# Scan input of a Mamba kernel from two time halves on TensorE's rows, with two levels of accumulating DMA instead of three

## The edit

The 64 steps of a block are split into two halves of 32. Rows 0 to 63 of `ut` and `mv` hold the carried state of the first half and its inputs, rows 64 to 127 the inputs of the second half and its own carried state at rows 96 to 111. A unit's scan input becomes four products of 64 rows and 256 columns, in two pairs whose products lie on different row halves and write different PSUM banks. The second pair waits for the first; in units 0, 2, 3, 10, 13 and 14 another product that formerly stood behind the unit stands between the pairs. A product of 64 rows per block makes the state in the middle, with a copy on ScalarE. The step-size product is split likewise on rows 0 and 64. The third level of the accumulating DMA is left out, and TensorE adds four planes instead of two. In the stage of the experts, the first expert waits for its gathered tokens by pairs, lists are made later, and statistics of the norm are taken one group ahead of their use.

```diff
-LEFT = 2
+LEFT = 4
...
-            def v_unit(g, c, u):
...
-                for h in range(N // HN):
-                    if c or u >= 2:
-                        pe.wait_ge(s["scan_done"], 2 * NU * g + 2 * u - 3 + h)
-                    mm = pe.matmul(pv[u % 2][:, h * HN:(h + 1) * HN, :], ut[q][b][:, et * P:(et + 1) * P],
-                                   mv[q][b][:, h * HN:(h + 1) * HN, :], start=True, stop=True)
-                mm.then_inc(s["v_done"], 1)
+            def v_part(g, c, u, k, h):
...
+                rows, to = slice(k * SPAN, (k + 1) * SPAN), slice(h * HN, (h + 1) * HN)
+                return pe.matmul(pv[u % 2][:, to, k * HT:(k + 1) * HT], ut[q][b][rows, et * P:(et + 1) * P],
+                                 mv[q][b][rows, to, 0:HT], start=True, stop=True)
+
+            def v_first(g, c, u):
+                et, b = unit(u)
                 if et == 0:
-                    pe.wait_ge(s["proj_read"], job_u(g, c, b) + 1)
+                    if b < NB - 1:
+                        pe.wait_ge(s["proj_read"], job_u(g, c, b + 1) + 1)
+                    else:
+                        pe.wait_ge(s["mid_read"], g + 1)
                     pe.wait_ge(s["moving_done"], NB * g + b + 1)
+                if c or u >= 2:
+                    pe.wait_ge(s["scan_done"], 2 * NU * g + 2 * u - 2)
+                v_part(g, c, u, 0, 0)
+                v_part(g, c, u, 1, 1).then_inc(s["v_half_done"], 1)
+
+            def v_second(g, c, u):
+                pe.wait_ge(s["v_half_done"], NU * g + u + 1)
+                v_part(g, c, u, 0, 1)
+                v_part(g, c, u, 1, 0).then_inc(s["v_done"], 1)
...
+            halfway = [(0, "front", conv(3)),
+                       (2, "own", z_part(0)),
+                       (3, "own", z_part(1)),
+                       (10, "pre", x_part(0)),
+                       (13, "pre", x_part(1)),
+                       (14, "pre", conv(0))]
...
                 for u in range(NU):
-                    v_unit(g, c, u)
+                    v_first(g, c, u)
+                    for f in amid.get(u, []):
+                        f()
+                    v_second(g, c, u)
                     for f in table.get(u, []):
                         f()
...
             def u_block(b):
...
+                        if b:
+                            mm = pe.matmul(flat[slot][MID_ROW:MID_ROW + N, :], mv[q][b - 1][0:SPAN, :, HT - 1],
+                                           ut[q][b - 1][0:SPAN, :], start=True, stop=True)
...
+            def mid_state(g, c):
...
+                pe.wait_ge(s["moving_done"], NB * (g + 1))
+                pe.wait_ge(s["proj_read"], job_u(g, c, NB - 1) + 1)
+                pe.matmul(flat[slot][MID_ROW:MID_ROW + N, :], mv[q][NB - 1][0:SPAN, :, HT - 1],
+                          ut[q][NB - 1][0:SPAN, :], start=True, stop=True).then_inc(s["mid_done"], 1)
...
             def dt_proj(g, c):
...
-                for i in range(2):
-                    slot = ring(job_dt(g, i), job_dt(0, i))
-                    for e in range(2):
-                        m = (2 * i + e) * P
-                        mm = pe.matmul(pp[slot][:, e, :], w_dt[:, m:m + P], dbc[:],
-                                       start=True, stop=True)
-                    mm.then_inc(s["proj_done"], 1)
+                slots_ = [ring(job_dt(g, i), job_dt(0, i)) for i in range(2)]
+                for e in range(2):
+                    for i in range(2):
+                        m, r = (2 * i + e) * P, i * DT_ROW
+                        mm = pe.matmul(pp[slots_[i]][:, e, :].rearrange("p (b t) -> p b t", b=NB), w_dt[r:r + ROWS, m:m + P], dbc[r:r + ROWS, :, TIME_ROW:KU],
+                                       start=True, stop=True)
+                        if e == 1:
+                            mm.then_inc(s["proj_done"], 1)
...
-                    bT = pD[0:BT, b * DBC + B_ROW:b * DBC + B_ROW + N]
-                    dve.tensor_tensor(mv[q][b][0:BT, :, :],
+                    bT = pD[:, b * DBC + B_ROW:b * DBC + B_ROW + N]
+                    dve.tensor_tensor(mv[q][b][:],
...
-            items = [(1, "back", add_eighths(2)),
-                     (3, "back", add_quarters(3)),
-                     (5, "back", add_eighths(3)),
+            items = [(3, "back", add_quarters(3)),
                      (7, "own", add_quarters(0)),
-                     (9, "own", add_eighths(0)),
                      (11, "own", add_quarters(1)),
-                     (13, "own", add_eighths(1)),
                      (15, "own", add_quarters(2))]
...
             def hidden(e):
...
+                    if e == 0:
+                        pe.wait_ge(pair_in[j], 32)
...
             make_list(0)
-            make_list(1)
             for e in range(NX):
                 hidden(e)
-                if e == 0:
-                    make_list(2)
-                    make_list(3)
-                elif e + 3 < NX:
-                    make_list(e + 3)
+                if e + 1 < NX:
+                    make_list(e + 1)
                 result(e)
```

More of the change, by code:

```diff
@@ L45 @@
 TJ = TC // P
-KV = BT + 64
+HT = BT // 2
+SPAN = P // 2
+TIME_ROW, MID_ROW = 32, 96
+KU = TIME_ROW + BT
+EDGE = HT + 1
 HN = 8
@@ L49 @@
 DBC = 96
-B_ROW, C_ROW = 32, 64
+B_ROW, DT_ROW, C_ROW = 32, 64, 80
+PAD = 32
+ROWS = 32
 U_FLOOR = 2.0 ** -80
 JOBS = 14
-LEFT = 2
+LEFT = 4
 P_NORM = 0
@@ L152, in build_mamba @@
         ident = sb("ident", [P, P])
-        tri = sb("tri", [BT, BT])
+        tri = sb("tri", [P, EDGE])
         zcol = sb("zcol", [P, 1])
@@ L161, in build_mamba @@
         xnT = [sb(f"xnT{q}", [P, DK, TC]) for q in range(2)]
-        tmp1 = sb("tmp1", [P, ET * TC])
-        t1 = tmp1[:, :].rearrange("p (e t) -> p e t", e=ET)
+        tmp1 = sb("tmp1", [P, PAD + ET * TC])
+        t1 = tmp1[:, PAD:PAD + ET * TC].rearrange("p (e t) -> p e t", e=ET)
         tmp3 = sb("tmp3", [P, ET * (TC + TAPS - 1)])
@@ L172, in build_mamba @@
         dl = [sb(f"dl{q}", [P, ET, TC]) for q in range(2)]
-        dbc = sb("dbc", [DBC, TC])
-        mv = [[sb(f"mv{q}{b}", [KV, N, BT]) for b in range(NB)] for q in range(2)]
-        ut = [[sb(f"ut{q}{b}", [KV, E]) for b in range(NB)] for q in range(2)]
+        dbc = sb("dbc", [DBC, NB, P])
+        mv = [[sb(f"mv{q}{b}", [P, N, EDGE]) for b in range(NB)] for q in range(2)]
+        ut = [[sb(f"ut{q}{b}", [P, E]) for b in range(NB)] for q in range(2)]
         da = [sb(f"da{e}", [P, NB, N, BT]) for e in range(ET)]
@@ L380, in prologue @@
                 act.wait_ge(s["zeroed"], 1)
+                act.wait_ge(s["ident_loaded"], 16 * (1 + NL))
+                act.wait_ge(s["padded"], 2 * NB + 2)
+                for to in (0, MID_ROW):
+                    act.activation(dbc[B_ROW:B_ROW + N, :, to:to + N],
+                                   ident[B_ROW:B_ROW + N, B_ROW:B_ROW + N].rearrange("p (o n) -> p o n", o=1
+                                                                               ).broadcast_to([N, NB, N]),
+                                   ACT.Copy).then_inc(s["one_set"], 1)
             def set_diag(l):
@@ L505, in dbc_copy @@
                     act.wait_ge(s["c_stored"], 16 * g)
-                act.activation(dbc[:], flat[job_xp(0) % 2][0:DBC, 0:TC], ACT.Copy).then_inc(s["proj_read"], 1)
+                act.activation(dbc[:, :, TIME_ROW:KU], flat[job_xp(0) % 2][0:DBC, 0:TC].rearrange(
+                    "p (b t) -> p b t", b=NB), ACT.Copy).then_inc(s["proj_read"], 1)
             def softplus_in(g, c):
@@ L538, in f, with mid_copy @@
                     act.wait_ge(s["proj_done"], job_u(g, c, b) + 1)
-                    rows = BT if b == 0 and starts_layer(c) else BT + N
-                    act.activation(ut[q][b][0:rows, :], flat[j % 2][0:rows, :], ACT.Copy
-                                   ).then_inc(s["proj_read"], 1)
-                return f
+                    if b == 0 and starts_layer(c):
+                        act.activation(ut[q][b][TIME_ROW:SPAN, :], flat[j % 2][TIME_ROW:SPAN, :], ACT.Copy)
+                        i = act.activation(ut[q][b][SPAN:KU, :], flat[j % 2][SPAN:KU, :], ACT.Copy)
+                    else:
+                        i = act.activation(ut[q][b][0:KU, :], flat[j % 2][0:KU, :], ACT.Copy)
+                    if b:
+                        i = act.activation(ut[q][b - 1][MID_ROW:MID_ROW + N, :], flat[j % 2][MID_ROW:MID_ROW + N, :],
+                                           ACT.Copy)
+                    i.then_inc(s["proj_read"], 1)
+                return f
+            def mid_copy(g, c):
+                q, j = c % 2, job_u(0, c, NB - 1)
+                act.wait_ge(s["mid_done"], g + 1)
+                act.activation(ut[q][NB - 1][MID_ROW:MID_ROW + N, :], flat[j % 2][MID_ROW:MID_ROW + N, :], ACT.Copy
+                               ).then_inc(s["mid_read"], 1)
             def exps(et, n0, n1):
@@ L582, in front @@
                     ut_copy(b)(0, 0)
+                mid_copy(0, 0)
```

(97 more changed lines are left out.)

42 lines of the change are left out of this document (14 added, 28 removed).

## The computation

```python
def scan_fn(carry, inp):
    h, v = carry
    dA_t, mi_t, C_t = inp          # mi = delta * B * x
    v = BETA * v + mi_t            # BETA = 0.6
    h = dA_t * h + v
    y_t = jnp.einsum('ben,bn->be', h, C_t)
    return ((h, v), y_t)
```

```python
probs = softmax(x @ choice_w)                # 8 experts
G, I = top_k(swapaxes(probs, -1, -2), 1024)  # tokens of each expert
h = silu(x[I] @ w1); out = zeros.at[I].add(G * (h @ w2))
```

## The kernel as it stood

| what | before |
|---|---|
| time, median of 3 runs | 2654.08 us (2652.47 to 2656.54) |
| profiled execution's own time | 2656.64 us |
| its span | 2654.8 us |
| TensorE matmul (PE) busy | 2302.3 us, 87% |
| TensorE weight load (PEld) busy | 1378.0 us, 52% |
| VectorE (DVE) busy | 1989.9 us, 75% |
| ScalarE (ACT) busy | 1710.9 us, 64% |
| GpSimd (POOL) busy | 1921.3 us, 72% |
| TensorE records | 8040 |
| mean granted clock | 0.934 |

### One profiled run, no edit

How to read it: one execution, slowest core, us unless ns; L and a number is a source line. 1 busy time by engine, 2 the same in 40 slices (tenths; PEclk the granted TensorE clock), 3 DMA queues, 4 the chain that set the end, 5 groups by cost and what they waited for, 6 DMA issues and landing times. The chain is left out here.

```text
span 2654.8 us, 30769 instructions
## 1 busy us (share of the span) xinstructions
PE 2302.3 (87%) x8040; PEld 1378.0 (52%) x8040; DVE 1989.9 (75%) x3026; ACT 1710.9 (64%) x3950; POOL 1921.3 (72%) x1045
## 2 busy tenths in 40 slices
PE   6999999999999998999999999999999856239994
PEld 4455555555555555555555555555555436126662
DVE  1888888888888887888888888888888863762212
ACT  5777777777777777777777777777777624012223
POOL 1788888888888887888888888888888870036772
PEclk8999999999999999999999999999999875569997
DMA  5688888888888888889888888888888886214555
GB/s 171 113 158 157 154 157 156 156 155 156 157 154 157 154 159 153 159 157 165 156 157 157 155 157 155 156 156 155 156 155 155 151 135 210 90 32 95 98 103 149
DMA packets 294721, 390.23 MB, mean 147 GB/s; under 512 B 16864, under 2 KB 206560, under 8 KB 294560
## 3 DMA queue, kind: packets, MB, share of 16 engines
q0 software_dynamic: 215760, 257.98, 63.1%
q1 hardware_dynamic: 77280, 130.65, 15.2%
q10 hardware_dynamic: 1584, 0.54, 0.1%
HBM read 124.36 MB, written 34.08 MB: 60 GB/s over the span
## 5 line engine op out<-in xcount | busy, mean ns | idle before, releaser
L1039 POOL TENSOR_TENSOR da<-da,cb 128x1024 f32<-128x1024 f32 x512 | 1385.9, 2707 | 310.5 <-DVE first L942 183.1
L937 DVE TENSOR_TENSOR_SCAN da<-da,pv 128x512 f32<-128x512 f32 x1024 | 1193.9, 1207 | 17.7
L767 PE MATMUL pv<-mv,ut 128*128 128x512 f32 x2048 | 1020.1, 621 | 115.9 <-DVE da L937 115.9
L555 ACT ACTIVATE da<-dl,rate 128x256 f32<-128x256 f32 x2048 | 845.8, 495 | 34.9 <-PE pY L778 30.4
L767 PEld LDWEIGHTS pv<-mv,ut 128*128 128x128 f32 x2048 | 377.0, 194 | 510.2 <-DVE da L937 264.8
L931 DVE TENSOR_TENSOR pv<-pv,first 128x16 f32<-128x16 f32 x512 | 90.2, 176 | 246.0 <-PE pv L767 238.0
L662 PE MATMUL pp<-xnT,w_in 128*128 128x256 f32 x1024 | 253.5, 393 | 2.8 <-ACT xnT L448 2.8
L662 PEld LDWEIGHTS pp<-xnT,w_in 128*128 128x128 f32 x1024 | 205.9, 201 | 94.4 <-issue 68.0
L688 PE MATMUL pp<-tmp,wdiag 128*128 128x256 f32 x1024 | 239.6, 382 | 0.0
L1070 POOL DMA_DIRECT2D da<-da x128 | 214.6, 1677 | 30.3 <-DMA da<-da 29.3
L688 PEld LDWEIGHTS pp<-tmp,wdiag 128*128 128x128 f32 x1024 | 191.7, 190 | 76.9 <-issue 54.7
(11 more groups left out here) (153 smaller groups left out, 2625.6 us busy)
## 6 DMA issues: line engine op xcount, KB each, us to landing
da<-da POOLq DMA_DIRECT2D x128, 1024.0 KB, 8.5
cb<-c_rows SPq DMA_DIRECT2D x128, 512.0 KB, 5.9
da<-da POOLq DMA_DIRECT2D x128, 512.0 KB, 6.0
da<-da POOLq DMA_DIRECT2D x128, 256.0 KB, 6.9
xo<-seq SPq DMA_DIRECT2D x32, 256.0 KB, 4.4
seq<-xo SPq DMA_DIRECT2D x32, 256.0 KB, 2.2
w<-in_w SPq DMA_DIRECT2D x16, 512.0 KB, 5.5
x_in<-seq SPq DMA_DIRECT2D x31, 256.0 KB, 2.8
```

Source lines behind the costliest of these rows:

```text
L555: ins_ = act.activation(da[et][:, :, n, :], dl[q][:, et, :].rearrange("p (b t) -> p b t", b=NB), ACT.Exp, scale=rate[c // NC][:, et, n:n + 1])
L767: mm = pe.matmul(pv[u % 2][:, h * HN:(h + 1) * HN, :], ut[q][b][:, et * P:(et + 1) * P], mv[q][b][:, h * HN:(h + 1) * HN, :], start=True, ...
L937: dve.tensor_tensor_scan(a[:, to], a[:, to], v[:, to], 0.0, ALU.mult, ALU.add).then_inc(s["scan_done"], 1)
L1039: pool.tensor_tensor(h, h, cb[:, b, :], ALU.mult).then_inc(s["p_done"], 1)
```

## Timing with the edit

Slower: a run takes 5.8% more time than it did.

The changed kernel takes 2810.06 us (median of four runs, 2802.48 to 2811.36) against 2655.31 us (2652.47 to 2660.44). The ratio is 1.0575, with an interval of 1.0549 to 1.0600: slower by about 155 us.

The account below looks back on a forecast made before the run. The prediction took TensorE to bound the scan stage: 11 us a chunk saved on scan input, less added work, nets -4 us, over thirty-two chunks -130 us, plus a few us in the experts, giving 2525 us, range 2420 to 2750.

Parts of the forecast that it names:

- TensorE binds where the change acts: Scan stage: TensorE is the bound, busy 112 of 120 us, against VectorE 102 and GpSimd 98.
- The added work: TensorE, per chunk: four middle states cost 3.8 us, two more planes in each of four sums 3.8 us.
- The shorter step-size product: TensorE, per chunk: paired step-size products return 0.9 us.
- The saving: Scan input on TensorE: about 0.7 us saved a unit from 1.88 us, 11 us a chunk.
- the prediction's main case: Scan input: paired products on disjoint row halves run together, halving a unit's streaming from 1.88 to 0.94 us.
- the wait between the pairs: Scan input: the wait between the halves costs at least 0.15 us, a record's mean of 0.62 us over its pace.
- the net sum: TensorE over a whole chunk: nets -4 us, which over thirty-two chunks gives -130 us.
- its four terms: TensorE, per chunk: scan input saves 11 us, middle states add 3.8, sums add 3.8, step-size products return 0.9.
- VectorE's cheaper operands: VectorE: the moving-operand products, 1.2 us each, halve.
- GpSimd's lighter load: GpSimd: one accumulating level leaves it, though it doesn't set the end.
- The experts' part: Expert stage: a few us gained by its earlier start.
- The prediction's strongest case for a slower kernel: Scan input: records keep order, a unit costs 1.41 us and the wait, a chunk grows 3.5 us; slower had chance 0.30.

## Review

### Why the prediction was wrong

The main cause of the slowdown is work added to TensorE where TensorE has no idle time. Most of it lies in one stretch of each chunk, here called the binding stretch: from VectorE's add that opens unit 12 to the one that opens unit 1 of the next chunk. Leaving out the four products that make the state in the middle of a block brought 109.5 of the 155 us back, and the binding stretch went from 25.73 to 22.37 us. Letting TensorE add two planes instead of four in each sum brought 75.0 us, about half of it in that stretch and the rest ahead of units 5 and 10. Both together brought 174.7 us, which leaves a kernel 20 us faster than before (without the carried state of second halves in its result). Against this the row halves saved little where it counts.

Step by step:

- That TensorE binds where the change acts was right in the mean and wrong as a rule for the whole chunk. It binds without a gap in the binding stretch (busy 20.40 of 20.40 us before), and in smaller places near units 5 and 10. In the rest it waits for VectorE.
- The added work was sized rightly. The prediction had 3.8 us a chunk for the middle states and 3.8 us for the sums; in the trace they hold TensorE 3.87 us and 3.7 us more. The shorter step-size product returned 0.67 us, not 0.9.
- The saving was mis-sized. The prediction took a unit from 1.88 us to about 1.2 and counted 11 us a chunk. The 1.88 us was the length of the line in the timeline, tail included; by starts, a unit held TensorE 1.72 us before, and now 1.40 us, or about 1.27 as two parted pairs. Summed over a chunk, the scan input went from 29.6 to 22.4 us, 7.2 us instead of 11, slow stretches included.
- The overlap itself came out as the prediction's main case had it. Two records of a pair start 7 ns apart, and where neither a wait nor a change of shape comes between, the next two follow 0.216 us after the first: two in the time of one. With both products on the same rows a pair took 1.06 instead of 0.63 us, two records more, and the kernel 220.7 us more. What was too low is the rest of a unit's 1.40 us. The records alone take 0.86 us; changing between full height and row halves at both ends adds 0.20 us, a term that the prediction left out; and the wait between the pairs costs 0.34 us, where the prediction had at least 0.15. The neighbours pay as well: a full-height product of eight records holds TensorE 1.92 us between two pairs, against 1.73 before.
- The step that failed outright is the net sum: "TensorE nets -4 us a chunk", and so 130 us less. With the sizes just given its four terms come to -0.3 us, so some 4 of the 9.4 us between the forecast -4 and the measured +5.4 us a chunk are size. The rest is place: the sum credited savings wherever they fell. Of the 7.2 us, about 1.0 lies in the binding stretch and 6.1 in the rest. There, the other eleven units took 45.79 us after and 45.58 before: the saving went into added sums and a middle state, waits, and projections at the lower clock. In the binding stretch the same kernel added 2.89 us of middle states, 1.85 of sums, 0.67 of convolution and projection, 0.08 of carried states and transposes, and 0.69 of waiting for a copy on ScalarE. With the 1.0 saved that makes the 5.2 us. The 0.67 us fit the longer neighbours of pairs, so the row halves themselves saved some 0.3 us a chunk there, an estimate.
- VectorE's cheaper operands (1.2 to 0.7 us each) and GpSimd's lighter load came as forecast and were worth nothing visible, since both engines only waited longer. The experts' part gained some 19 us, a little more than "a few".
- The prediction's strongest case for a slower kernel, near 2755 us, had the two records of a product keep their order, so that only the second of one overlaps the first of the next. A pair would then hold TensorE for three record times, and three times 0.215 us looks like the 0.63 measured; but the starts 7 ns apart, and the two records that pairing saves, show another make-up: two record times and 0.20 us for the changes of shape. The Trainium skill, in "TensorE: Matmul & The Clock Gate" (Part 3, The mechanism), says that tiles on different rows overlap. The 7 ns agree. The sum of this case does not follow from its terms either: 1.41 us and a wait of 0.15 save 5.1 us over 16 units, which with 6.7 us added is 1.6 us a chunk and a time near 2705 us; 3.5 us a chunk need a wait of 0.27. That this case came nearest to the 2810.06 us was luck. The range stopped at 2750 us, short of the prediction's own case, and that case too was netted over the whole chunk.

The order of work was not the cause: with the six products moved behind the second pair the kernel took 2786.15 us, and the binding stretch stayed at 25.6 us. Nor was the lower clock: with TensorE kept busy ahead of units 9 and 10 the granted clock rose from 0.899 to 0.941 and the kernel took 2806.72 us; where the clock then stayed up throughout, a chunk was some 0.8 us shorter. What the 0.69 us of waiting for a copy on ScalarE and the 12 us of later start are worth was not tried.

### What to carry to other kernels

Before netting what a change adds to an engine and takes from it, find the stretch of the period in which that engine has no idle time, and net there alone. Of the 6.1 us a chunk saved here where TensorE waits, none came through; the 2.89 us of middle states added where it does not wait cost at least their length, for leaving them out gave 3.36 us a chunk back. Take a product's price from start to start in the timeline, not from the length of its line. Products paired on separate rows did run side by side here, but count what stands around them: with about 0.2 us for the changes of shape and 0.34 us for a wait between the pairs, a unit went from 1.72 to 1.40 us and not to 0.86, and its neighbours grew.

### What the hardware showed that I had not expected

Going from full-height products to row halves has a price of its own. A convolution product between two pairs holds TensorE 1.92 us (1361.91 to 1363.83), and two in a row 3.66 us (1357.62 to 1361.28), so the eight records in the middle take 1.74 us and the changes of shape at the two ends about 0.19 us. The output product of L859 shows the same, 1.93 us between pairs against 1.73 before the change. By the starts of its records the first takes 0.320 us, the last 0.309 and the six between 0.216 each. A pair has the same two ends, 0.32 and 0.31 us for its two steps. "TensorEngine Tiling (Array Packing)" in the Trainium skill (Key Properties) says that changing the tiling mode drains TensorE. The longer record ahead of a change would fit that. The longer record behind it starts together with its own weight load, while inside a run of full-height products each load starts a record earlier, so this part looks like a load that is no longer hidden. What makes either record longer, no run takes apart.

Two products of 64 rows on the same row half took 1.06 us, more than the 0.86 us (four times 0.215) of the same columns at full height. Their records start 0.320, 0.216, 0.216 and 0.306 us apart: the excess is at the two ends again, and not a price of sharing the rows.

The granted clock fell after some of TensorE's idle times and not after others, and mending it in one place let it fall in another: after the same wait of 1.60 us a sum took 3.30 us in some chunks and 1.99 us in others.
